# A decoder of two layers: a product of zeros left out of the mixing layer, and finer transfers at the end of both expert layers

## What was changed

In the mixing layer's read-out the product of zeros is left out, and the first product of each half of `PS[6]`'s partitions carries the start flag instead. In both expert layers the result rows are loaded in eight transfers of two tiles instead of four of four, with a semaphore for each, and DVE waits for them by twos. In the last expert layer the output is stored in eight transfers of two tiles too. Since DVE goes through the first results of a group before its second ones, its order there changes from four and four to two and two.

```diff
@@ first expert layer, SyncE
-        gathered = [sem(f"gathered{i}") for i in range(NT // 4)]
+        gathered = [sem(f"gathered{i}") for i in range(NT // 2)]
-                for j in range(NT // 4):
-                    sp.dma_start(XN[:, 4 * j:4 * j + 4, :],
-                                 y_rows[1 + 4 * j * P:1 + 4 * (j + 1) * P, :].rearrange("(t p) d -> p t d", p=P)).then_inc(gathered[j], 16)
+                for j in range(NT // 2):
+                    sp.dma_start(XN[:, 2 * j:2 * j + 2, :],
+                                 y_rows[1 + 2 * j * P:1 + 2 * (j + 1) * P, :].rearrange("(t p) d -> p t d", p=P)).then_inc(gathered[j], 16)
@@ first expert layer, VectorE
-                    if t % 4 == 0:
-                        dve.wait_ge(gathered[t // 4], 16)
+                    if t % 2 == 0:
+                        dve.wait_ge(gathered[t // 2], 16)
@@ last expert layer, SyncE
-                for j in range(NT // 4):
-                    sp.dma_start(GR[:, 4 * j:4 * j + 4, :, :],
-                                 y_rows[1 + 8 * j * P:1 + 8 * (j + 1) * P, :].rearrange("(t p q) d -> p t q d", p=P, q=2)).then_inc(
+                for j in range(NT // 2):
+                    sp.dma_start(GR[:, 2 * j:2 * j + 2, :, :],
+                                 y_rows[1 + 4 * j * P:1 + 4 * (j + 1) * P, :].rearrange("(t p q) d -> p t q d", p=P, q=2)).then_inc(
                         gathered[j], 16)
-                for j in range(NT // 4):
-                    sp.wait_ge(added, 8 * (j + 1))
-                    sp.dma_start(g.out[:, 4 * j:4 * j + 4, :], g.X[:, 4 * j:4 * j + 4, :]).then_inc(out_stored, 16)
-                sp.wait_ge(out_stored, 16 * (NT // 4))
+                for j in range(NT // 2):
+                    sp.wait_ge(added, 4 * (j + 1))
+                    sp.dma_start(g.out[:, 2 * j:2 * j + 2, :], g.X[:, 2 * j:2 * j + 2, :]).then_inc(out_stored, 16)
+                sp.wait_ge(out_stored, 16 * (NT // 2))
@@ last expert layer, VectorE
-                for j in range(NT // 4):
+                for j in range(NT // 2):
                     dve.wait_ge(gathered[j], 16)
                     for q, m in enumerate((mult1, mult2)):
-                        for t in range(4 * j, 4 * j + 4):
+                        for t in range(2 * j, 2 * j + 2):
                             if q:
-                                dve.wait_ge(added, 8 * j + t % 4 + 1)
+                                dve.wait_ge(added, 4 * j + t % 2 + 1)
                             dve.scalar_tensor_tensor(g.X[:, t, :], GR[:, t, q, :], m[:, t:t + 1], g.X[:, t, :], ALU.mult,
                                                      ALU.add).then_inc(added, 1)
@@ mixing layer, TensorE, read_out(t)
-                    pe.matmul(PS[6][:, :], zero[:, :], zero[:, 0:1].to_broadcast([1, NP * P]), start=True, stop=False)
                     for q in range(NP):
                         for h in range(2):
                             pe.matmul(PS[6][h * HDW:(h + 1) * HDW, q * P:(q + 1) * P], VV[:, r, q * P + h * HDW:q * P + (h + 1) * HDW],
-                                      PTm[:, r, h * NP + q, :], start=False, stop=False)
+                                      PTm[:, r, h * NP + q, :], start=(q == 0), stop=False)
```

## The program it belongs to

```python
def hebbian_scan(q, k, v, gamma):          # mixing layer, 8 heads of 64
    def step(W, inp):
        q_t, k_t, v_t, g_t = inp
        decay = jnp.exp(-g_t * DT)[:, None, None, None]
        W = decay * W + ETA * (k_t[..., :, None] * v_t[..., None, :])
        o = jnp.einsum('bhd,bhde->bhe', q_t, W)
        return (W, o)
...
heb = hebbian_scan(q, k, v, gamma)
x = x + heb @ w_out + b_out
...
out = jnp.einsum('szfc,zfcm->sm', combine, eo)     # first expert layer: one result row for each row
...
for e in range(E):                                 # last expert layer: two results for each row
    h = jax.nn.silu(x @ w1[e].T) * (x @ w3[e].T)
    out = out + wte[:, e:e + 1] * (h @ w2[e].T)
```

## Where the time went without the edit

| | us |
|---|---|
| median of 3 runs | 1749.55 (1747.53 to 1751.8) |
| the profiled execution, its time | 1751.08 |
| its span in the profile | 1749.3 |
| PE busy | 1474.2 (84%) |
| DVE busy | 1048.4 (60%) |
| ACT busy | 892.5 (51%) |
| POOL busy | 947.0 (54%) |

### Profiler output for the unedited kernel

How to read it: one execution, slowest core, us unless ns; L and a number is a source line. 1 busy time by engine, 2 the same in 40 slices (tenths; PEclk the granted TensorE clock), 3 DMA queues, 4 the chain that set the end, 5 groups by cost and what they waited for, 6 DMA issues and landing times. The chain is left out here.

```text
span 1749.3 us, 29587 instructions
## 1 busy us (share of the span) xinstructions
PE 1474.2 (84%) x10646; PEld 1222.4 (70%) x10646; DVE 1048.4 (60%) x2026; ACT 892.5 (51%) x1585; POOL 947.0 (54%) x763
## 2 busy tenths in 40 slices
PE   5887888899977876984989997985794999999993
PEld 1566567577854665982668887973683888888883
DVE  6777878779967864536775454458737432322224
ACT  4897798799934643643712235535443422223230
POOL 0599699799936834962021135030533638593871
PEclk8899999999988996996989998988885999999997
DMA  3000101011021026513000000030034512242144
GB/s 137 16 35 25 49 26 49 25 50 49 26 78 35 2 92 230 195 64 125 2 1 25 1 1 1 1 91 8 2 97 185 158 50 102 83 145 79 58 154 165
DMA packets 54075, 118.81 MB, mean 68 GB/s; under 512 B 14070, under 2 KB 34940, under 8 KB 46512
## 3 DMA queue, kind: packets, MB, share of 16 engines
q1 hardware_dynamic: 45200, 84.00, 13.8%
q0 software_dynamic: 8576, 32.91, 5.6%
q10 hardware_dynamic: 160, 0.02, 0.0%
HBM read 92.41 MB, written 24.43 MB: 67 GB/s over the span
## 5 line engine op out<-in xcount | busy, mean ns | idle before, releaser
L878 POOL TENSOR_TENSOR HC<-H,CB 128x512 f32<-128x512 f32 x256 | 322.5, 1296 | 77.2 <-DVE H L786 63.3
L604 ACT ACTIVATE UT<-DTXT,BT 128x512 f32<-128x512 f32 x256 | 181.7, 712 | 28.1 <-PE ps L452 27.6
L452 PE MATMUL ps<-ident,UT 128*128 128x128 f32 x1024 | 165.9, 287 | 28.5 <-DVE H L786 16.6
L452 PEld LDWEIGHTS ps<-ident,UT 128*128 128x128 f32 x1024 | 123.5, 147 | 90.1 <-DVE H L786 41.1
L614 ACT ACTIVATE dA<-DT,nA 128x512 f32<-128x512 f32 x256 | 181.6, 711 | 3.3 <-DVE H L786 3.2
L786 DVE TENSOR_TENSOR_SCAN H<-dA,ps 128x512 f32<-128x512 f32 x128 | 152.3, 1212 | 45.1 <-PE ps L452 34.6
L786 DVE TENSOR_TENSOR_SCAN H<-dA,HL,ps 128x512 f32<-128x512 f32 x128 | 157.4, 1267 | 25.7 <-PE ps L452 17.5
L461 PE MATMUL ps<-ident,HC 128*128 128x128 f32 x1024 | 157.8, 282 | 12.2 <-POOL HC L878 10.5
L2323 DVE TENSOR_TENSOR f_XN<-f_XN,ps 128x1024 f32<-128x1024 f32 x39 | 47.6, 1221 | 153.7 <-PE ps L160 153.7
L461 PEld LDWEIGHTS ps<-ident,HC 128*128 128x128 f32 x1024 | 122.6, 146 | 19.9 <-POOL HC L878 19.5
L158 PE MATMUL ps<-f_W,f_DIT 128*128 x312 | 128.0, 410 | 1.7 <-issue 1.7
(11 more groups left out here) (628 smaller groups left out, 4148.6 us busy)
## 6 DMA issues: line engine op xcount, KB each, us to landing
CB<-m_c_rows SPq DMA_DIRECT2D x16, 1024.0 KB, 4.5
f_w<-in_f_w SPq DMA_DIRECT2D x16, 1024.0 KB, 5.1
f_stage<-in_f_w POOLq DMA_DIRECT2D x15, 1024.0 KB, 5.1
f_stage<-in_f_w SPq DMA_DIRECT2D x9, 1024.0 KB, 6.8
f_xn_rows<-f_XN SPq DMA_DIRECT2D x8, 512.0 KB, 12.2
f_W<-f_y_rows SPq DMA_DIRECT2D x4, 1024.0 KB, 8.8
f_rows_in<-f_DI SPq DMA_DIRECT2D x23, 128.0 KB, 2.0
f_DI<-f_rows_in SPq DMA_DIRECT2D x23, 128.0 KB, 2.2
```

The costliest lines, as they stand in the source:

```text
L452: ins = pe.transpose(PS[4 + G % UR][:, t * P:(t + 1) * P], UT[:, n % 2, t, c * P:(c + 1) * P], g.ident[:, :])
L604: act.activation(UT[:, N % 2, t, :], DTXT[:, k % 2, t, :], ACT.Copy, scale=BT[:, k % 2, t, n:n + 1]).then_inc(ut_ready, 1)
L878: pool.tensor_tensor(HC[:, y, :], H[:, s, :], CB[:, n // 4 % CR, n % 4, :], ALU.mult).then_inc(hc_ready, 1)
```

## A guess before measuring

PE was taken to bound the mixing layer's loop, and DVE the last expert layer after its first landing. Savings of 4.3 + 1.9 + 0.6 = 6.8 us from 1749.55 gave 1742.8, predicted as 1743 us, range 1739.5 to 1747.5.

## Timing with the edit

Change in run time: -0.43%.

The changed kernel takes 1741.94 us (median of 5 runs, 1740.5 to 1742.43) against 1749.59 us of the kernel before in the same session: a ratio of 0.9957, 95% interval 0.9943 to 0.997, about 7.5 us less. A second session, beside the experiments, gave 1739.07 us and a ratio of 0.9942 (0.9922 to 0.9962).

What follows compares the result with a forecast made beforehand.

Steps and rivals of the forecast that it cites:

- the main cause: Mixing layer's loop: PE is the bound, so dropping 16 products of zeros gives 3.2 to 5.1 us, likeliest 4.3.
- the caution that a part might be latency: Mixing loop: part of each 0.32 us step may be latency shown anyway, so 0.2 to 0.32 us each.
- The first expert layer: First expert layer's loads: pieces half as large, DVE starts behind the same kind of wait; 0.6 us saved.
- The last expert layer: Last expert layer: earlier first landing, about 1.3 us, and smaller last store, perhaps 0.6 us; together 1.9 us.
- The tail behind its last addition: Last expert layer: last store takes 3.0 us from DVE's end to the span's end; half the bytes, perhaps 0.6 less.
- The forecast's bound: Last expert layer's loads: a quarter of the 4 MB needs at most about 2.6 us, or DVE would have stalled.
- VectorE bounds the rest, and only the first landing counts: Last expert layer: DVE's gapless 12.76 us, not the transfer, bounds it; halving the first piece saves about 1.3 us.
- The rival, the clock: Behind the mixing loop: PE clock falls earlier or stays low longer, ending at about 1754 us; slower had chance 0.05.

## Looking back

### Why the prediction was right

The change saves about 7.5 us of 1749.6, ratio 0.9957 (0.9943 to 0.997); 1743 us had been forecast and 1741.94 us was measured. The direction, the size and the main cause were right. One of the smaller terms was half of what was measured, and one sentence of the reasoning was wrong.

- **The main cause is the mixing layer.** TensorE bounds its loop over 16 tiles (157.8 of 160 us busy at the full clock), and the product of zeros stood in its stream. The prediction gave it 4.3 us, from a range of 3.2 to 5.1 us. With the product left out alone, and the expert layers as before, the kernel had a ratio of 0.9972 (4.9 us, interval 2.4 to 7.5 us), and the loop from the first to the last read-out went from 150.5 to 145.8 us. The whole step of 0.31 to 0.32 us came back; the caution that a part might be latency was not needed. Its make-up: with the product made twice, the second added 0.23 us; over 128 columns instead of 512 the product cost 0.15 us. So 0.23 us are columns and 0.08 us fixed. For the flag that replaces it, the Trainium skill (PSUM — Partial Sum Buffer, section The four PSUM rules) says that a matmul with the start flag clears the marks of the whole bank over the partitions it writes; by that rule one flagged product for each half of the partitions opens all 512 columns, and a product over them all is not needed. What the trace shows of it is only that the flag has no price: the products that carry it start where the zeros had started, and the sixteen of a read-out take 1.09 us with it and without.
- **The first expert layer gave 1.3 us where 0.6 us had been forecast.** The forecast took half of the last layer's figure because the pieces are half as large. Measured, the first landing of 256 KB came 2.8 us behind the issue and that of 512 KB 4.1 us: 1.3 us for 256 KB, about 200 GB/s. That rate of the first pieces is the term that was mis-sized; in the last layer 512 KB less saved only 1.5 us. In the trace before, this layer's loads started slowly, at 119 to 150 GB/s for about a microsecond, and reached 345 to 386 GB/s only from 3 us behind the issue on (40 slices of 0.3 us, from 786 us on):

```profile
GB/s 0 0 0 7 119 143 150 225 307 287 365 382 386 386 382 369 355 352 352 352 352 345 348 352 345 260 65 7 0 0 27 0 0 0 0 0 0 0 0 0
```

  With only the first load split, though, the first layer's third piece came 3.9 us behind the first, 768 KB at 200 GB/s. So the slow stretch is not bound to the first piece alone, and why it is slow was not tried.
- **The last expert layer gave about 2 us where 1.9 us had been forecast.** From the issue of its loads to the end it took 19.6 and 19.05 us in two traces of the changed kernel, against 21.1 to 21.5 us in the traces of five kernels with the old last layer. VectorE started 1.5 us sooner (forecast 1.3). The tail behind its last addition fell from 3.0 us to 2.8 and 2.5 us (forecast 0.6 less; 2.4 us with the stores made finer alone). The forecast's bound, that a quarter of the loads takes at most 2.6 us or VectorE would have stalled, does not follow from its rows: VectorE needs 12.76 / 4 = 3.2 us for a quarter, so that is all that its unbroken work shows. At the 388 GB/s measured later a quarter takes 2.7 us, so the figure was near, by luck as far as the rows go.
- **The sentence that was wrong: "VectorE bounds the rest, and only the first landing counts".** It was nearly true of the kernel before and is not of the changed one. With half of VectorE's additions left out, the stretch from the issue of the loads to the end stayed at 19.5 us: 6.3 MB of loads and stores at 388 GB/s take 16.2 us, and with the 2.8 us ahead of them that chain is now about as long as VectorE's. With only the first load split, VectorE started as early as with eight loads but waited 1.26 us in the first and 1.10 us in the last expert layer for the next large piece, and no gain could be measured (ratio 1.0002, 0.9988 to 1.0016). The forecast of time did not suffer, since the change made all pieces smaller and not only the first.
- **The rival, the clock, did not act.** It had been feared that the clock would fall sooner or stay low longer behind the mixing loop. Over the 673 us between that loop and the last layer's loads the mean granted clock was 0.93 of full speed before and after, and over the whole run 0.920 and 0.922. The rival was also priced too high: one per cent of 670 us is 6.7 us, just the forecast gain, which would end near 1749.5 us; 1754 us needs 1.7 per cent.

What stays open is why single executions scatter by several microseconds. Between 1300 and 1400 us the mean granted clock was 0.78 in the trace of the kernel before and 0.81 in that of the changed kernel, but it does not follow the change: it was 0.81 too with only the last layer's loads made finer, or with the product of zeros made twice, 0.79 with that product left out alone, and 0.78 with only the last layer's stores changed. What part of the scatter goes with it was not tried.

### What to carry to other kernels

Where an engine is busy without a gap, the step from the start of an instruction to the start of the next one is what leaving it out gives back, and not its duration: the step was 0.32 us, the duration 0.39 us, and the loop got shorter by 0.31 to 0.32 us a tile. Where a batch of loads feeds an engine and its stores follow on the same queue, work out both chains, the engine's (first landing + work + tail) and the bytes', before making pieces smaller: here both came to about 19.5 us after one halving, and a further one of the first piece gave nothing. Split the whole batch and not only its head, or the wait moves to the first large piece. Work given to a second engine can slow the first: here 24 additions beside GpSimd's took VectorE as long as 32 alone.

### What the runs showed of the hardware

- GpSimd closes the last expert layer with a drain of 10.5 us (10.9 us in one kernel) and the first with one of 4.8 us, in every kernel traced. It issues indirect transfers in both, but the mixing layer, where it issues none, ends with one of 6.6 us, so these alone are not the cause; what sets the length was not found. A drain is hidden as long as GpSimd's last instruction is early enough; in the one kernel with eight additions given to GpSimd near the end, it started at 1735.7 us and made the kernel 4 us longer than its last store.
- VectorE's additions with two inputs in on-chip memory, 0.48 us each alone, took up to 0.94 us while GpSimd added two tiles from the same memory; ScalarE's work beside them is not the cause, since one of the slow ones ran when ScalarE had been done for 1.5 us.
- Time from issue to the first landing of a batch: in the first expert layer 2.0 us for 128 KB, 2.8 to 2.9 us for 256 KB, 3.9 to 4.2 us for 512 KB (rows of 1 KB); in the last 2.8 us for 256 KB, 3.8 to 4.2 us for 512 KB, 5.3 to 5.7 us for 1,024 KB (runs of 2 KB). Later pieces of 512 KB landed 1.35 to 1.6 us apart.
- Moving the stores from the loads' queue to another engine's made the loads later by 1.65 us in all and the end by 1.4 to 1.9 us; one queue, in which the loads stand first, was the better order.
